# Context keys moved behind the causal attention, dense queries and keys in the last cross attention, weighted norms in two passes

## Chip, cores and metric

The kernel runs on one core of a Trainium2 chip. The metric is device time in microseconds (us) of one execution, the median of several.

## What is computed

Two decoder layers on x of shape (4, 512, 128), with a context of (4, 77, 64). Everything is float32. Cut to its blocks:

```python
# layer 0
x = x + token_mix(layernorm(x))                    # shift by half the sequence, norm, k, v, scan, output
y = ln(layernorm(x), ln1_g, ln1_b)                 # "LN1", weighted
y = y + mha(y, y, a1, causal=True)                 # 16 heads of 32; softmax first, then a strict upper mask
y = ln(y, ln2_g, ln2_b)                            # "LN2", weighted
x = x + y + mha(y, ctx, a2, causal=False)          # 77 context tokens, mlp of 512 in each mha
x = x + float8_mlp(layernorm(x))
# layer 1
x = x + gated_linear_attention(layernorm(x))       # 16 heads of 8, "gla"
qh = (layernorm(x) @ Wq + bq)                      # last cross attention, "xa": 16 heads of 8
kh, vh = (layernorm(ctx) @ Wk + bk), (layernorm(ctx) @ Wv + bv)
x = x + softmax(qh @ kh.T / sqrt(8)) @ vh @ Wo + bo
x = x + mixture_of_8_experts(layernorm(x))         # "moe", two of them for each token
```

## The kernel before

Two batches are in flight at a time and two passes do all four. A batch (`b`, `it`) has three streams of work: `m` for what takes the whole batch (the context's keys and values, the causal attention, the gated linear attention) and one for each half of 256 tokens (norms, cross attentions, mlps). Tokens lie on partitions for norms (tiles of 128x128), and TensorE turns them to feature-major for the projections.

The order in which each engine works is planned when the program is built. `batch_parts` lists the parts of a batch: a stream, a tag, an engine, a cost in us (from the table `PLAN`, by the part's name), what it comes after, and which PSUM banks it opens ("one" bank or a "pair" of the eight). `schedule` takes them one by one, greedily: of all parts whose predecessors are planned and whose banks can be had, that which can start first, in each stream in the order written. The result, `ORDER`, fixes each engine's instruction queue; at run time semaphores hold each part until its inputs are there. Two parts are exclusive (`ALONE`): only one batch at a time is in the causal attention, and one in the gated linear attention.

The places that the change touches:

- **Context keys and values**, tags `ck_xa` and `ck_a2` (TensorE lines 744 and 745, ScalarE 1204 to 1210, GpSimd 1862). In each batch's stream `m` they come first, ahead of the causal attention's projections (lines 755, 761). For each of the two cross attentions, 4 matmuls 64x128x77 give the keys, one the values; ScalarE copies them out, for `xa` with four instructions that add the bias; GpSimd adds the values' bias.
- **Padded heads of xa.** The heads of `xa` have 8 features, but are laid out as if they had 32: `wq["xa"]` and `wk["xa"]` are 512 columns wide, zeros but for 8 of each 32 (memsets at line 1819, loads with strides). So a half's queries are two parts of two matmuls of 128x256 (`quarters`, line 896), copied out with bias and scale by four instructions (line 1343) to `wide_q`. `spread_keys` (line 1858, GpSimd) multiplies the keys with a mask into `xk_wide`, so that the scores of four heads are one matmul of 128x308 (line 927).
- **The weighted norms LN1 and LN2.** VectorE takes statistics (1607, 1611, 1618), GpSimd raises the variance to -1/2 (line 1905), VectorE writes the normed tile (line 1623, two tensor_scalars), then multiplies by the weights (1629) and adds the offset (1631), both as 128x256 instructions, with a wait after each, and takes the statistics of the result for the norm that follows.
- **Loads.** SyncE issues nearly all; ScalarE's queue issues those of the context's weights (group `w_ctx`) after GpSimd's memsets ("zeroed"). The front starts with the group `w_mix`.

GpSimd's spread of the a2 keys (`keys_a2`) comes in the order behind the last scaling of the causal attention's probabilities. For the first batch, the preparation of later weights (`prep`, `prep_w`) follows its causal attention, and the second batch's causal attention waits for it.

## Time and profile before

| | us |
|---|---|
| median of 3 runs | 1008.6 (1006.43 to 1010.68) |
| the profiled execution's own time | 1008.97 |
| its span, first to last instruction | 1007.2 |
| TensorE busy | 864.3 |
| VectorE busy | 728.7 |
| ScalarE busy | 593.2 |
| GpSimd busy | 440.1 |
| mean granted TensorE clock, share of full speed | 0.928 |

PE is TensorE's matmuls, PEld its weight loads, DVE VectorE, ACT ScalarE, POOL GpSimd, SP SyncE. L744 is line 744 of the kernel. The trace records a float32 matmul as two instructions, so that 4 matmuls stand as x8. A timeline's bracket gives the idle time of the engine before the group and what ended it. A run has these stages: 0 to 65 us the first front (loads, token mix, first norms), to about 165 the first batch's causal attention, to about 250 the second's, to about 350 the a2 cross attention and the mlps, to 417 the gated linear attention, to about 510 the last cross attention and the experts; then the second pass, whose front runs from about 510 to 556 us, beside the end of the first.

### The profile page before, as it was taken

To read this page: it belongs to the slowest core of one execution; us is meant where nothing else is said; L and a number is where in the kernel's file an instruction comes from. 1 tells how busy PE (TensorE), PEld (TensorE's weight loads), DVE (VectorE), ACT (ScalarE), POOL (GpSimd) and SP (SyncE) were. 2 spreads that over 40 slices of the span, in tenths; PEclk is the share of its full clock that TensorE was granted. 3 is DMA by queue.
4 is the path that set the end of the run, shared out by engine and by line. 5 is a ranking of instruction groups with operands and counts; after the bars stand their busy time and mean duration, and the time that the engine had idled before them with its cause. 6 is when DMAs were issued, how large, how long until landed. Compare 5 with 4: busy or idle time off the path is not lost.

```text
span 1007.2 us, 17173 instructions
## 1 busy us (share of the span) xinstructions
PE 864.3 (86%) x6266; PEld 576.3 (57%) x6266; DVE 728.7 (72%) x1704; ACT 593.2 (59%) x1218; POOL 440.1 (44%) x457
## 2 busy tenths in 40 slices
PE   1759997989899879888998989899898998879997
PEld 0524555556767733467774445565675784346785
DVE  3756887688786568887647788787778656879752
ACT  1434894878465654365634478689655565446662
POOL 4332566466344215634223355665635321473420
PEclk9968998989999999899977899899899999989996
DMA  6510000000000000000000000000000000000000
GB/s 98 133 31 0 2 2 1 1 1 2 2 1 2 1 1 0 1 1 1 7 1 16 1 1 2 1 1 2 1 1 1 2 2 1 0 0 1 2 1 21
DMA packets 33645, 8.69 MB, mean 9 GB/s; under 512 B 23555, under 2 KB 33179, under 8 KB 33563
## 3 DMA queue, kind: packets, MB, share of 16 engines
q1 hardware_dynamic: 27840, 7.23, 3.4%
q10 hardware_dynamic: 5723, 0.37, 0.4%
q8 instruction: 51, 0.84, 0.4%
q14 instruction: 31, 0.25, 0.1%
HBM read 6.55 MB, written 1.05 MB: 8 GB/s over the span
## 4 chain that ended last, share of the span: by engine, by line
PE 46%; DVE 32%; ACT 9%; issue 7%; POOL 5%; DMA 1%; SPq 1%; DVEq 0%; POOLq 0%; ACTq 0%
PE psum L896 5%; PE psum L770 5%; PE psum L908 5%; PE psum L778 5%; DVE scratch L1623 4%; DVE nmax L1480 4%; PE psum L927 4%; PE psum L934 3%; ACT room_p L1234 3%; DVE stat L1607 3%; PE psum L755 3%; DVE wide_k L1577 2%; PE psum L1068 2%; DVE scratch L1653 2%; DVE sm L1648 2%
## 5 line engine op out<-in xcount | busy, mean ns | idle before, releaser
L1868 POOL TENSOR_TENSOR room_p<-room_p,rrec 128x1024 f32<-128x1024 f32 (+3 forms) x128 | 159.1, 1254 | 130.8 <-DVE rrec L1484 130.0
L1234 ACT ACTIVATE room_p<-psum,nmax 128x512 f32<-128x512 f32 x256 | 173.0, 700 | 31.7 <-DVE nmax L1480 31.3
L1480 DVE TENSOR_REDUCE nmax<-psum 128x2 f32<-128x1024 f32 x128 | 154.1, 1211 | 17.9 <-PE psum L770 17.7
L1905 POOL TENSOR_TENSOR rstd<-var_eps,minus_half 128x2 f32<-128x2 f32 x96 | 67.4, 702 | 224.0 <-DVE var_eps L1618 212.5
L770 PE MATMUL psum<-wide_k,wide_q 32*128 32x512 f32 x512 | 111.3, 670 | 25.3 <-ACT room_p L1234 15.4
L1923 POOL TENSOR_TENSOR scratch<-scratch,sm 128x616 f32<-128x616 f32 x64 | 77.3, 1215 | 95.9 <-DVE sm L1659 95.9
L778 PEld LDWEIGHTS psum<-ident,room_p 128*128 128x128 f32 x640 | 74.8, 149 | 51.2 <-POOL room_p L1868 24.6
L1359 ACT ACTIVATE wide_v<-psum 77x1024 f32<-77x1024 f32 x64 | 64.7, 1017 | 55.6 <-PE psum L934 55.4
L778 PE MATMUL psum<-ident,room_p 128*128 128x128 f32 x640 | 91.2, 292 | 6.5 <-POOL room_p L1868 4.8
L927 PE MATMUL psum<-wide_k,wide_q 128*128 128x308 f32 x256 | 79.1, 440 | 4.5 <-issue 2.4
L934 PE MATMUL psum<-ident,scratch 128*77 128x128 f32 x512 | 69.3, 280 | 4.0 <-DVE scratch L1653 3.4
L770 PEld LDWEIGHTS psum<-wide_k,wide_q 32*128 32x128 f32 x512 | 36.0, 190 | 63.0 <-ACT room_p L1234 32.2
L888 PE MATMUL psum<-ident,scratch 128*128 128x128 f32 x160 | 35.6, 320 | 38.2 <-DVE scratch L1623 38.1
L934 PEld LDWEIGHTS psum<-ident,scratch 128*77 128x77 f32 x512 | 59.3, 151 | 15.8 <-issue 7.6
L1363 ACT ACTIVATE scratch<-scratch 128x616 f32<-128x616 f32 x64 | 45.7, 714 | 34.4 <-DVE scratch L1653 33.8
L1648 DVE TENSOR_REDUCE sm<-psum 128x8 f32<-128x616 f32 x64 | 49.8, 779 | 19.6 <-PE psum L927 19.5
L1892 POOL TENSOR_TENSOR wide_v<-wide_k,wide_q 128x512 f32<-128x512 f32 x32 | 42.3, 1344 | 46.4 <-DVE wide_k L1577 46.2
L927 PEld LDWEIGHTS psum<-wide_k,wide_q 128*128 128x128 f32 x256 | 45.0, 190 | 23.3 <-issue 9.9
L1234 ACT ACTIVATION_READ_ACCUMULATOR room_p<-psum,nmax 128x1 f32 x256 | 56.2, 220 | 0.0
L888 PEld LDWEIGHTS psum<-ident,scratch 128*128 128x128 f32 x160 | 19.4, 155 | 59.8 <-DVE scratch L1623 48.6
L1653 DVE TENSOR_TENSOR scratch<-psum,sm 128x616 f32<-128x616 f32 x64 | 51.2, 800 | 2.2
L1657 DVE TENSOR_REDUCE sm<-scratch 128x8 f32<-128x616 f32 x64 | 49.8, 778 | 0.8 <-ACT scratch L1363 0.8
(262 smaller groups left out, 1785.4 us busy)
## 6 DMA issues: line engine op xcount, KB each, us to landing
...
```

The lines of the kernel that those rows point to most:

```text
L770: mk = mm(ps[:, k, :], wide_q[b][r, m, tok(i)], wide_k[b][r, m, :], start=True, stop=True)
L778: m = pe.transpose(ps[:, tok(g)], p_ring[:, n % P_RING, g, tok(j)], ident[:, :])
L927: m = mm(ps[:, k, 0:HG * CK], wide_q[b][:, f, tok(i)], xk_wide[b][:, f].rearrange("p h t -> p (h t)"), start=True, stop=True)
L934: m = pe.transpose(ps[0:CK, k // 4, (k % 4) * P:(k % 4 + 1) * P], xp(b, h, n)[:, k, :], ident[:, :])
L1234: ins = A(p_ring[:, n % P_RING, g, :], ps[:, k, :], ACT.Exp, bias=nmax[b][:, n % 2, g:g + 1], accum_out=rsum[b][:, n % 2, g:g + 1])
L1359: A(xpT(b, h), ps[0:CK].rearrange("p n (h s) -> p (n h) s", h=4), ACT.Copy).then_inc(*free)
L1480: V.tensor_reduce(nmax[b][:, n % 2, 2 * p:2 * p + 2], ps, AX_X, ALU.max, negate=True).then_inc(*by("row_max", n, p))
L1648: V.tensor_reduce(top, s4, AX_X, ALU.max).then_inc(*step())
L1653: V.tensor_tensor(xp(b, h, n).rearrange("p (n h) t -> p n h t", n=2), s4, last(top, CK), ALU.subtract).then_inc(*free)
L1868: G.tensor_tensor(part_p, part_p, last(rrec[b][:, n % 2, 2 * p:2 * p + 2], T - (n % NT) * P), ALU.mult).then_inc(*by("p_scaled", n, p))
L1905: return G.tensor_tensor(dst, src, minus_half[0:src.shape[0], :].to_broadcast([src.shape[0], n]), ALU.pow).then_inc(*by(*tell))
L1923: G.tensor_tensor(xp(b, h, n), xp(b, h, n), last(sm[b][:, 2 * h + n % 2, 2, :], CK), ALU.mult).then_inc(*by("xprobs", t, h, n))
```

## The change

Everything of `ck_xa` and `ck_a2` moves from ahead of the causal attention to behind it, in each engine's stream and in the plan; `keys_a2` now also comes after `ck_a2`. Queries and keys of `xa` lose their padding: 128 columns in place of 512, one matmul and one ScalarE instruction for a half's queries and for a batch's keys; the spread on GpSimd now takes one tile of keys 16 times under another mask, and the scores use the same tile of queries for all heads. The memsets and loads follow. The weighted norms become two passes of scalar_tensor_tensor on tiles of 128x128: (x - mean) * weight, a part of its own (`ln1_pre`, `ln2_pre`) without a wait for GpSimd, then times the reciprocal deviation plus the offset. All costs in `PLAN` are new, and a second table, `LEAN`, adds between -1 and 1 us to a part's start where the planner compares candidates (not to the start that it then books). `TABLES` names two more parts for the activation table's cost. The values' weights stay padded.

```diff
...
+LEAN = {
+    "a1.d.dve": -0.7, "a1.e.act": 0.67, "a1.g.0.pool": -0.39, "a1.g.1.pool": -0.88, "a1.g.2.pool": -0.91,
...
+    "xa_q.act": -0.63, "xa_q.pe": -0.57, "y_a1.pool": 0.83, "y_a2.pool": -0.61, "y_b1.pool": 0.4,
...
         at = chain(h, ("mixed", h), (("mix_scan", h), "dve"), ("pe", 0.5, ("one", "mixed", h)), ("dve", 1.3), ("pool", 1.03))
-        at = chain(h, ("ln1_norm", h), at, ("dve", 2.2), ("pool", 1.03))
+        part(h, ("ln1_pre", h), "dve", 0.5, (("mixed", h), "dve"))
+        at = chain(h, ("ln1_norm", h), at, ("dve", 1.5), ("pool", 0.7))
         at = normed(h, "a1_norm", LN_A1, at, 0.95)
...
         part(h, ("y_xa", h), "pool", 0.7, (("xa_norm", h), "dve"))
-        at = quarters(h, "xa_q", at, "act", 0.85, "q_xa")
+        at = chain(h, ("xa_q", h), at, ("pe", 0.45, ("one", "q_xa", h)), ("act", 0.4))
         at = cross("xa", h, at)
...
             part("m", ("a1", "o", v), "dve", 0.3, (("a1", "v", v), "pe"))
+    for t in ("xa", "a2"):
+        part("m", "ck_" + t, "pe", 1.1 if t == "xa" else 1.8, ("ctx_norm", "act"), (("in_norm", 1), "act"), opens=[(("pair", "CK", t), ("ck_" + t, "act"))])
+        part("m", "ck_" + t, "act", 0.8 if t == "xa" else 0.95, ("ck_" + t, "pe"))
+        if t == "xa":
+            part("m", "ck_xa", "pool", 1.3, ("ck_xa", "act"))
     if first:
...
         chain("m", "prep_w", ("prep_c", "dve"), ("pe", 1.5, ("one", "w1"), ("one", "w2"), ("one", "wr")), ("act", 1.6))
-    part("m", "keys_a2", "pool", 2.3, (("a1", "g", A1_STEPS - 1, 1), "pool"))
+    part("m", "keys_a2", "pool", 2.3, (("a1", "g", A1_STEPS - 1, 1), "pool"), ("ck_a2", "act"))
     for h in both:
...
             behind = sum(at[k] for k in at if k[0] == b)
-            if best is None or (start, behind) < best[0:2]:
-                best = (start, behind, key, fit[1])
+            turn = start + LEAN.get(plan_name(tag, e), 0.0)
+            if best is None or (turn, behind) < best[0:2]:
+                best = (turn, behind, key, fit[1], start)
         if best is None:
             break
-        start, _, key, names = best
+        _, _, key, names, start = best
         b, stream, e = key
...
                         yield "a1", "v", n - 3
+
+                for t, n in (("xa", 0), ("a2", 1)):
+                    need("w_ctx")
+                    pe.wait_ge(*emptied("CT"))
+                    pe.wait_ge(*emptied("T", LN_IN, 1))
+                    ps, full = room("CK", t)
+                    if t == "xa":
+                        mm(ps[:, 0, 0:CK], wk[t][:, :], ctx_fm[b][:, n, :], start=True, stop=True)
+                    else:
+                        for m_ in range(NM):
+                            mm(ps[:, 0, m_ * CK:(m_ + 1) * CK], fl(wk[t])[:, tok(m_)], ctx_fm[b][:, n, :], start=True, stop=True)
+                    mm(ps[0:CK, 1, :], ctx_fm[b][:, n, :], fl(wv[t]), start=True, stop=True).then_inc(*full)
+                    yield "ck_" + t
...
                             f = 2 * hf + k
-                            m = mm(ps[:, k, 0:HG * CK], wide_q[b][:, f, tok(i)], xk_wide[b][:, f].rearrange("p h t -> p (h t)"), start=True, stop=True)
+                            m = mm(ps[:, k, 0:HG * CK], wide_q[b][:, 0 if t == "xa" else f, tok(i)], xk_wide[b][:, f].rearrange("p h t -> p (h t)"), start=True, stop=True)
                         m.then_inc(*full)
...
-                    for j in range(2):
-                        pe.wait_ge(*emptied("q_" + t, h, j))
+                    if t == "xa":
+                        pe.wait_ge(*emptied("q_xa", h))
+                    else:
+                        for j in range(2):
+                            pe.wait_ge(*emptied("q_a2", h, j))
                     pe.wait_ge(*at("keys_spread", t))
...
                 pe.wait_ge(*emptied("T", LN_XA, h))
-                yield from quarters("xa_q", "q_xa", fl(wq["xa"]))
+                ps, full = room("q_xa", h)
+                mm(ps[:, 0:TH], wq["xa"][:, :], fm1_h[b][h], start=True, stop=True).then_inc(*full)
+                yield "xa_q", h
                 yield from cross("xa")
...
             sp.wait_ge(sem("zeroed"), 1)
-            load("w_xa", wq["xa"][:, :, 0:DS], a["L1_xattn_Wq"].rearrange("c (h d) -> c h d", d=DS))
+            load("w_xa", wq["xa"][:, :], a["L1_xattn_Wq"])
+            load("w_xa", xa_bq[:, :], col(a["L1_xattn_bq"]))
             load("w_xa", row["xa_bo"], a["L1_xattn_bo"].partition_broadcast(P))
                 r = slice(DH * g, DH * g + DS)
-                load("w_xa", xa_bq[r, :], a["L1_xattn_bq"].rearrange("(m g d) -> g d m", g=HG, d=DS)[g])
                 load("w_xa", wo["xa"][r, :, :], a["L1_xattn_Wo"].rearrange("(m g d) c -> g d m c", g=HG, d=DS)[g])
...
             act.wait_ge(sem("zeroed"), 1)
-            for w, src in ((wk, "Wk"), (wv, "Wv")):
-                load_on(act, "w_ctx", w["xa"][:, :, 0:DS], a["L1_xattn_" + src].rearrange("c (h d) -> c h d", d=DS))
+            load_on(act, "w_ctx", wk["xa"][:, :], a["L1_xattn_Wk"])
+            load_on(act, "w_ctx", wv["xa"][:, :, 0:DS], a["L1_xattn_Wv"].rearrange("c (h d) -> c h d", d=DS))
             load_on(act, "w_ctx", xa_bv[:, :, 0:DS], a["L1_xattn_bv"].rearrange("(h d) -> h d", d=DS).partition_broadcast(CK))
-            for g in range(HG):
-                load_on(act, "w_ctx", xa_bk[DH * g:DH * g + DS, :], a["L1_xattn_bk"].rearrange("(m g d) -> g d m", g=HG, d=DS)[g])
+            load_on(act, "w_ctx", xa_bk[:, :], col(a["L1_xattn_bk"]))
             for w, src in ((wk, "wk"), (wv, "wv")):
...
                             yield "a1", "x", n, p
+
+                act.wait_ge(*filled("CK", "xa"))
+                ps, free = held("CK", "xa")
+                A(xk["xa"][b], ps[:, 0, 0:CK], ACT.Identity, bias=xa_bk[:, 0:1])
+                A(xv["xa"][b], ps[0:CK, 1, :], ACT.Copy).then_inc(*free)
+                yield "ck_xa"
+                act.wait_ge(*filled("CK", "a2"))
+                ps, free = held("CK", "a2")
+                A(f2(xk["a2"][b]), ps[:, 0, 0:NM * CK], ACT.Copy)
+                A(xv["a2"][b], ps[0:CK, 1, :], ACT.Copy).then_inc(*free)
+                yield "ck_a2"
...
                 act.wait_ge(sem("xa_col"), 1)
-                yield from queries("xa")
+                act.wait_ge(*filled("q_xa", h))
+                ps, free = held("q_xa", h)
+                A(wide_q[b][:, 0, half(h)], ps[:, 0:TH], ACT.Identity, bias=xa_bq[:, 0:1], scale=DS ** -0.5).then_inc(*free)
+                yield "xa_q", h
                 yield from cross("xa")
...
-                def affine_rows(ln, g_row, b_row):
-
-                    dve.wait_ge(*at("normed", ln, h))
-                    V.tensor_tensor(y_n, normed, bc(g_row, 2), ALU.mult).then_inc(*step())
-                    dve.wait_ge(*stepped())
-                    V.tensor_tensor(y_n, y_n, bc(b_row, 2), ALU.add).then_inc(*step())
+                def centre_rows(ln, src, g_row):
+
+                    for n in range(2):
+                        ins = V.scalar_tensor_tensor(y_n[:, n, :], src[:, n, :], mean_var[:, n, 0:1], g_row, ALU.subtract, ALU.mult)
+                    ins.then_inc(*by("centred", ln, h))
+
+                def scale_rows(ln, b_row):
+
+                    dve.wait_ge(*at("rstd", ln, h))
+                    dve.wait_ge(*at("centred", ln, h))
+                    for n in range(2):
+                        ins = V.scalar_tensor_tensor(y_n[:, n, :], y_n[:, n, :], rstd[b][h][:, n:n + 1], b_row, ALU.mult, ALU.add)
+                    ins.then_inc(*step())
                     dve.wait_ge(*stepped())
...
                 yield "mixed", h
-                norm(LN_LN1, x_n)
-                affine_rows(LN_LN1, row["ln1_g"], row["ln1_b"])
+                centre_rows(LN_LN1, x_n, row["ln1_g"])
+                yield "ln1_pre", h
+                scale_rows(LN_LN1, row["ln1_b"])
                 stats(LN_A1, y_n)
...
-            for t in (wk["xa"], wv["xa"], xa_bk, xa_bv, wq["xa"], wo["xa"], xa_bq):
+            for t in (wv["xa"], xa_bv, wo["xa"]):
                 ins = G.memset(t[tuple([slice(None)] * len(t.shape))], 0.0)
...
                     pool.wait_ge(*emptied("CK", t))
-                    own = head_rows[:, :].unsqueeze(2).to_broadcast([P, HG, CK]).unsqueeze(1).to_broadcast([P, NM, HG, CK])
-                    G.tensor_tensor(xk_wide[b], xk[t][b].unsqueeze(2).to_broadcast([P, NM, HG, CK]), own, ALU.mult).then_inc(*by("keys_spread", t))
-
-                need("w_ctx")
-                pool.wait_ge(*emptied("CK", "xa"))
-                G.tensor_tensor(xv["xa"][b], xv["xa"][b], fl(xa_bv), ALU.add).then_inc(*by("xv_biased"))
-                yield "ck_xa"
+                    if t == "xa":
+                        G.tensor_tensor(xk_wide[b].rearrange("p f h t -> p (f h) t"), bc(xk[t][b], H), last(hb[:, :, 0], CK), ALU.mult).then_inc(*by("keys_spread", t))
+                    else:
+                        own = head_rows[:, :].unsqueeze(2).to_broadcast([P, HG, CK]).unsqueeze(1).to_broadcast([P, NM, HG, CK])
+                        G.tensor_tensor(xk_wide[b], xk[t][b].unsqueeze(2).to_broadcast([P, NM, HG, CK]), own, ALU.mult).then_inc(*by("keys_spread", t))
+
                 for n in range(A1_STEPS):
                         yield "a1", "g", n, p
+                need("w_ctx")
+                pool.wait_ge(*emptied("CK", "xa"))
+                G.tensor_tensor(xv["xa"][b], xv["xa"][b], fl(xa_bv), ALU.add).then_inc(*by("xv_biased"))
+                yield "ck_xa"
                 if (b, it) == (0, 0):
...
```

## Rows read from the trace of the kernel before

**Rows 1.** The page, part 1: busy us (share) and instructions of each engine.
```profile
PE 864.3 (86%) x6266; PEld 576.3 (57%) x6266; DVE 728.7 (72%) x1704; ACT 593.2 (59%) x1218; POOL 440.1 (44%) x457
```

**Rows 2.** Part 2 of the page: TensorE's busy tenths in 40 equal slices.
```profile
PE   1759997989899879888998989899898998879997
```

**Rows 3.** Windows: busy PE, PEld, DVE, ACT, POOL; granted clock, DMA share, GB/s.
```profile
0.00:90.00 90.00, 49.30 (x182) 26.39 (x182) 50.30 (x163) 25.20 (x54) 30.76 (x63) 0.89 0.38 73
38.00:65.00 27.00, 10.69 (x51) 6.07 (x50) 22.59 (x76) 9.20 (x21) 11.53 (x16) 0.67 0.21 40
160.00:170.00 10.00, 6.44 (x45) 3.86 (x43) 9.02 (x21) 3.64 (x10) 5.28 (x6) 1.00 0.00 1
252.00:300.00 48.00, 43.11 (x347) 33.48 (x345) 37.96 (x90) 26.31 (x40) 20.72 (x23) 0.96 0.00 1
420.00:480.00 60.00, 53.95 (x471) 40.95 (x473) 48.44 (x104) 34.18 (x55) 24.38 (x25) 0.98 0.00 1
480.00:510.00 30.00, 29.08 (x214) 23.78 (x210) 17.84 (x81) 15.34 (x33) 7.37 (x11) 0.97 0.02 6
535.00:565.00 30.00, 26.78 (x84) 14.88 (x85) 26.98 (x93) 10.66 (x23) 12.85 (x17) 0.72 0.00 1
```

**Rows 4.** Groups by form, xa's queries: busy, mean ns, idle before.
```profile
L896 PE MATMUL psum<-scratch,wq_xa 128*128 128x256 f32 x64 | 20.6, 475 | 0.0
...
L1343 ACT ACTIVATE wide_q<-psum,xa_bq 128x256 f32<-128x256 f32 x32 | 13.3, 468 | 8.4 <-PE psum L896 8.4
```

**Rows 5.** Timeline of TensorE: start, length, line, form, count, idle before.
```profile
417.26 5.33 PE L896 MATMUL psum<-scratch,wq_xa 128*128 128x256 f32 x12
...
424.27 2.24 PE L927 MATMUL psum<-wide_k,wide_q 128*128 128x308 f32 x8
```

**Rows 6.** Timeline of VectorE at 423 us.
```profile
423.15 0.42 DVE L1638 TENSOR_TENSOR x<-psum,x 128x256 f32<-128x256 f32 x1 [2.42 <-PE psum L908]
```

**Rows 7.** Timeline of GpSimd: the spread of the xa keys.
```profile
410.44 2.70 POOL L1858 TENSOR_TENSOR wide_k<-xk_xa,head_rows 128x1232 f32<-128x1232 f32 x1
```

**Rows 8.** Groups of instructions by form, the context's xa keys.
```profile
L744 PE MATMUL psum<-ctx_fm,wk_xa 64*128 64x77 f32 x32 | 4.5, 279 | 0.0
...
L1204 ACT ACTIVATE xk_xa<-psum,xa_bk 128x77 f32<-128x77 f32 x16 | 3.8, 319 | 7.9 <-PE psum L745 7.9
```

**Rows 9.** Chain of waits, first front: start, us, what.
```profile
35.50 1.04 PE psum L744 x8
...
38.88 0.27 ACT scratch L1387
```

**Rows 10.** Timeline of TensorE, second front.
```profile
536.63 1.11 PE L744 MATMUL psum<-ctx_fm,wk_xa 64*128 64x77 f32 x8
```

**Rows 11.** Windows of line 744 alone, then of line 745 alone, whole span.
```profile
0.00:1007.00 1007.00, 9.47 (x64) 8.69 (x64) 0.93 0.04 9
...
0.00:1007.00 1007.00, 9.05 (x16) 1.88 (x16) 0.93 0.04 9
```

**Rows 12.** Timeline of VectorE in the first front: LN1 of two halves.
```profile
47.60 0.60 DVE L1623 TENSOR_SCALAR scratch<-x,mv,rstd 128x128 f32<-128x128 f32 x2
...
49.15 0.49 DVE L1607 BATCH_NORM_STATS2 stat<-y 128x6 f32<-128x128 f32 x2
...
57.25 0.83 DVE L1629 TENSOR_TENSOR y<-scratch,rows 128x256 f32<-128x256 f32 x1
```

**Rows 13.** Lines 1556 and 1629: duration ns min/median/max, first and last start, form.
```profile
L1556 DVE SCALAR_TENSOR_TENSOR wide_o<-wide_o x4: 685/838/992, 366.7 to 869.1; 128x512 f32<-128x512 f32 x4
...
L1629 DVE TENSOR_TENSOR y<-scratch,rows x16: 424/426/826, 48.2 to 759.5; 128x256 f32<-128x256 f32 x16
```

**Rows 14.** Chain of waits, the loads ahead of the first instruction.
```profile
8.33 7.32 DMA rows<-in_L_xattn_ln_b_dram
```

**Rows 15.** Timeline of TensorE, first filling of the causal attention.
```profile
91.15 3.42 PE L770 MATMUL psum<-wide_k,wide_q 32*128 32x512 f32 x8 [1.48 <-ACT room_p L1234]
95.17 3.50 PE L778 MATMUL psum<-ident,room_p 128*128 128x128 f32 x16 [0.60 <-POOL room_p L1868]
```

139 lines of the change are left out of this document (66 added, 73 removed), and 39 rows, old and new, of tables (LEAN, PLAN).

## The prediction

> **What bounds the kernel now.** I read the page first. TensorE is busy 864.3 us of the 1007.2 us span, 86%, VectorE 72%, the others less [rows 1]; the forty slices show it near empty in the first, half idle in the third, and at 8 or 9 tenths almost throughout from the fourth to the end [rows 2]. So there are two kinds of stretch. In a front (load, token mix, first norms) VectorE orders the work; behind it TensorE is the bound. The windows by stage say the same: from 38 to 65 us VectorE works 22.59 of 27 us and TensorE 10.69 at a granted clock of 0.67; from 480 to 510 us TensorE works 29.08 of 30 [rows 3]. TensorE's busy time up to 90 us is 49.3 us [rows 3], so behind it stand 815 us of work in 917 us: 102 us of idle time in the part that TensorE bounds. A microsecond of TensorE work removed there counts for a good part, work of ScalarE or GpSimd for little.
>
> **Dense queries of the last cross attention.** Today each half of each batch (8 in all) computes 512 padded columns: 4 matmuls of 128x256, which the trace records as two each (64 records, 20.6 us busy) and 4 ScalarE copies (32, 13.3 us) [rows 4]. The change leaves a quarter: it removes 15.4 us of TensorE and 10.0 us of ScalarE. What of it is on the path I read at 417 us. TensorE runs 6 such matmuls in 5.33 us, then the output projection of the other batch, two more, and only at 424.27 the first scores [rows 5]. VectorE is idle 2.42 us before 423.15, waiting for exactly that projection [rows 6], and from there works almost without a break to 448 us. If VectorE alone bounded the stage, a pass would gain those 2.4 us, 4.8 in the two passes; if TensorE did throughout, all 15.4. From 420 to 480 us TensorE has 53.95 of 60 us and VectorE 48.44, and the next 30 us are TensorE's [rows 3], which is nearer to the upper end: I take 11 us. The scores themselves, the spread of the keys (the same 1232 elements on GpSimd, 2.70 us, done at 413.14, 4 us before the queries' matmuls start [rows 7]) and the values stay as they are. If that cover were gone the spread would cost up to 2.7 us a pass.
>
> **Dense keys of the context.** One matmul and one ScalarE instruction in place of four: of 4.5 us on TensorE and 3.8 us on ScalarE a quarter stays [rows 8]. This goes together with the move.
>
> **Context keys and values behind the attention.** In the first front they stand on the path: TensorE 35.50 to 37.42 (the second batch's keys and values, the first row and a values' matmul of 0.88 us), ScalarE 37.44 to 38.88 copies them out, and only then the mixer's tanh starts [rows 9]. Without them the first batch's norm is copied out at 35.4 to 36.4, its projections take 1.1 us, and the tanh can start near 37 rather than at 38.88: 1.8 us earlier. The bounds are 1.2 us (what of it the second batch's later turn may give) and 3.4 us (the whole piece of the chain); I take 2. In the second front three such groups stand on TensorE at 519.4, 536.6 and 548.7 us: 2.0, 3.7 and 3.7 us, 9.3 us, because the clock granted there is 0.72 in the mean [rows 3]; the middle one's first matmuls are shown [rows 10]. VectorE is 26.98 of 30 us busy from 535 to 565 us [rows 3], so of these 9.3 us between nothing and all count; I take 3, the first group and a little more.
> The work does not vanish. Both lines hold 9.47 + 9.05 = 18.5 us of TensorE today [rows 11]; less three quarters of 4.5 they keep 15.2 us, now where its time is short: each batch's 3.8 us fall at the end of its causal attention, or inside the other batch's. There are gaps: from 160 to 170 us TensorE works 6.44 of 10 us, from 252 to 300 us 43.11 of 48 [rows 3]. A new wait comes too: the spread of the a2 keys on GpSimd waits for ScalarE's copy of them, and behind it in that engine's order stand the a2 probabilities and norms; a2's scores are some 15 us later, so I price it at nothing, at most 2.3 us a batch if the copy is late. For the whole landing the bounds are nothing and 15.2 us; two thirds in gaps leave 5 us, which I take.
>
> **Norms in two passes.** LN1 and LN2, 16 halves in all. Today: two tensor_scalars, a multiply and an add of 128x256, from 47.60 to 49.15: 1.55 us; where GpSimd works beside it, 56.63 to 58.98: 2.35 us, the multiply and the add 0.83 each and a wide pair before them [rows 12]. The change: two scalar_tensor_tensors before the reciprocal deviation is there, two behind it. The trace has none of 128 columns. A 128x512 one takes at least 685 ns and a 128x256 tensor_tensor 424 [rows 13], about 1.0 ns for a column, so 128 columns make 0.29 us; a pair overlaps by 0.09 as the statistics' pair does, 0.50 us, and with the gap 0.54. Both pairs: 1.08 us. A pair as fast as the statistics' (0.49 us) gives 0.94 together; one as slow as the tensor_scalars' (0.60) 1.26. So a half saves 0.29 to 0.61 us, I take 0.45, and what is left behind the GpSimd power falls from 1.55 to 0.54, since the first pass covers its wait. In each front 4 halves lie in a stretch that VectorE bounds, there with one slow one: 7.0 us today (1.55 + 1.56 + 2.35 + 1.55), 4.3 after: 2.7 a front, 5.4 (3.8 to 7). The 8 halves of LN2 stand in the middle, where TensorE is at nine tenths: 3.6 us of VectorE, of which I count 3 with the shorter chain (0 to 8).
> The Trainium skill speaks against this edit: "VectorE: DVE Perf Modes", section "The TRN2 errata", prices a VectorE instruction in SBUF at 58 cycles plus its columns, halved for a tensor_scalar in the two-port mode, which an instruction with two tensors doesn't get. By it the old form is an estimated 0.91 us and the new 0.78, 0.13 us a half and 2 us in all, in place of 7. The trace's pair of tensor_scalars takes 0.60 us [rows 12], not the 0.25 that this gives, so I stay with the rows.
>
> **The rest.** Seven memsets become three and the loads have fewer and larger pieces. Hidden: the front starts with the mixer's load, which lands at 15.65 us, 7.32 us behind its issue [rows 14]; without that cover it would be worth 1 us either way. The table costs for the two preparation steps only steer the order.
> The order is the part that I can't price. All costs are new, and a lean of up to 1 us for each step now decides which comes next. Every engine's queue is rearranged through the run. Nothing in the trace says how much of the 102 us idle this takes or adds; a tenth of it is 10 us. I take nothing for it and widen the range by it on both sides.
>
> **The sum**, against the profiled execution's own 1008.97 us (span 1007.2, 1.8 outside it; the median shown is 1008.6): queries 11, first front 2 + 2.7, second front 3 + 2.7, LN2 3, less 5 for the landing: 19.4 us. 1008.97 - 19.4 = 989.6. I say 989 us. By the skill's price for the norms it would be some 5 us more.
>
> **Rivals.**
> 1. The new order closes gaps. For it: idle TensorE time of 102 us in a stretch that should have little, and shares of 64% to 97% between windows [rows 3]. Against: the same kind of greedy planner made both. A fifth of the idle time gone: 989 - 20 = 969 us.
> 2. The queries' gain is hidden: VectorE bounds the last cross attention, its maxima, differences and sums being almost seamless from 423 to 448 us, and a faster TensorE waits for it. 4.8 in place of 11, and the landing at 10 in place of 5: 989.6 + 6.2 + 5 = 1001 us. Against: TensorE at 29.08 of 30 us right behind.
> 3. Slower: the landing collides. A batch's context work takes a pair of PSUM banks and a turn of every engine just where the other batch's causal attention wants pairs for its scores: TensorE 3.8, ScalarE 0.8 + 1.0 and GpSimd's bias 1.3 us in a row, 6.9 us, and the pipeline of scores, maxima and probabilities has to fill again, which in its first filling leaves TensorE idle 1.48 + 0.60 = 2.1 us [rows 15]. 9.0 us a batch, 36 us for four. The price decides above 24.4 us (the 19.4 of the sum and the 5 already in it), 6.1 us a batch: 1008.97 - 24.4 + 36 = 1021 us. Against: ScalarE works only 3.6 of 10 us from 160 to 170 [rows 3], so the copies would be taken at once.
>
> **How the numbers follow.** Forecast 0.45 (its own range 979 to 998), order closes gaps 0.24, gain hidden 0.20, collision 0.11. The measurement tells about 0.5%, 5 us, from no change: faster is below 1003.6, slower above 1013.6. Faster: 0.45 + 0.24 + two thirds of 0.20 = 0.82; a third of the hidden case (0.07) and a third of the collision (0.04) make 0.11 the same; slower 0.07. The unknown bounds together (queries 4.8 to 15.4, landing 0 to 15.2, norms 3.8 to 15, order 10 or more either way) reach from 963 to 1006; that leaves out the far end of rival 1 and rival 3.
>
> **What would show it.** Queries' matmuls at 16 records and about 5 us; the first scores of the last attention 3 to 5 us behind the turned norm instead of 7; the causal attention's projections starting near 61 us instead of 65.3; no context matmul before them; the pairs of scalar_tensor_tensors at 0.50 us; TensorE's busy time near 845 us. If the span falls by more than TensorE's busy time and the fronts together, it is the order; if the idle time grows by what the busy time falls, rival 2. A wait of scores for a bank beside the context work is rival 3. The forecast is wrong if the norms' pairs take 0.8 us or if the first attention starts no earlier.

## The result, and the profile after

The changed kernel takes 947.96 us in the median of 4 runs (944.86 to 949.13); the kernel before, measured beside it, 1009.55 us (1006.43 to 1010.68). The ratio is 0.939, with a 95% interval of 0.936 to 0.942: 61.6 us faster, three times the 19.4 of the forecast, and below the range. The profiled execution has a span of 943.1 us against 1007.2, 64.1 us less, and a mean granted TensorE clock of 0.962 against 0.928. Over its nine executions the changed kernel's mean clock is 0.943 to 0.964; over those of the kernel before it is 0.924 to 0.936. Two executions, one of a second measurement of the changed kernel (below) and one of the kernel with doubled context work, were disturbed, took 1551 and 1364 us, and are left out of their medians.

The page after, part 1, TensorE's busy tenths from part 2, and the granted clock in the same slices; they answer [rows 1] and [rows 2]:

```profile
PE 825.2 (87%) x6194; PEld 543.0 (58%) x6194; DVE 717.5 (76%) x1704; ACT 575.4 (61%) x1180; POOL 439.3 (47%) x453
...
PE   1699997999999978789987999898999998877998
...
PEclk9889998999999999899986999998999999999998
```

TensorE's busy time falls by 39.1 us, not by the 18.8 that its removed work explains (15.4 of the queries, 3.4 of the context's keys), and its idle time falls by 25 (1007.2 - 864.3 = 142.9, 943.1 - 825.2 = 117.9). VectorE's falls by 11.2. One trace is not the last word on this: in a second traced execution of the same changed kernel (the repeat below) TensorE is busy 832.8 us at a mean clock of 0.954. So of the fall in TensorE's busy time 12.7 to 20.3 us are instructions that stayed and ran faster, depending on which of the two executions is taken. The third and fourth slice, 5 and 9 tenths before, are both at 9 now. Windows of the changed kernel at the same four places as in [rows 3]:

```profile
0.00:90.00 90.00, 58.22 (x280) 30.87 (x282) 61.68 (x190) 38.79 (x92) 41.62 (x67) 0.91 0.39 74
38.00:65.00 27.00, 21.99 (x62) 11.04 (x61) 22.63 (x76) 7.78 (x13) 11.46 (x16) 0.75 0.18 44
420.00:480.00 60.00, 58.02 (x483) 44.86 (x482) 42.60 (x147) 37.21 (x63) 19.90 (x23) 0.97 0.02 6
480.00:510.00 30.00, 21.72 (x100) 15.21 (x101) 25.18 (x94) 10.66 (x21) 11.35 (x16) 0.77 0.04 10
```

From 38 to 65 us TensorE works 21.99 us in place of 10.69, beside the same 22.6 of VectorE. What fills it stands in the timeline of TensorE (start, length, line, form, count, idle before):

```profile
46.24 0.69 PE L931 MATMUL psum<-ident,scratch 128*128 128x128 f32 x2 [3.42 <-DVE scratch L1667]
47.76 1.22 PE L951 MATMUL psum<-WoT,scratch 64*128 64x128 f32 x4 [0.83 <-DVE scratch L1751]
48.91 0.69 PE L931 MATMUL psum<-ident,scratch 128*128 128x128 f32 x2
49.96 1.22 PE L951 MATMUL psum<-WoT,scratch 64*128 64x128 f32 x4 [0.37 <-DVE scratch L1751]
51.11 6.05 PE L785 MATMUL psum<-scratch,wq_a 128*128 128x512 f32 x8
57.00 3.60 PE L785 MATMUL psum<-scratch,wk_a 128*128 128x512 f32 x8
```

The first batch's projections start at 51.1 us (65.3 before), while the second batch is still in its token mixing, and VectorE's first row maximum comes at 65.6 us (88.4 before). In the old kernel TensorE worked only those 10.69 of the 27 us from 38 to 65.

Cut at marks that every kernel has (the first and last row maximum of VectorE in each pass's two attentions, the first and last scan of the gated linear attention), the spans of the main kernels of this study divide as follows, in us. "Old" and "new order" are the orders of work, with the choice of PSUM banks, of the kernel before and of the changed one; the experiments are described below. Each column is one traced execution; the two traced executions of the changed kernel differ by 5.1 us in span.

| stage | before | edits without the move, old order | all edits, old order | old code, new order | changed | changed, context in front |
|---|---|---|---|---|---|---|
| to the first row maximum | 88.4 | 88.1 | 87.3 | 71.9 | 65.6 | 69.5 |
| both attentions | 155.7 | 153.7 | 156.6 | 169.4 | 160.8 | 166.6 |
| to the first scan | 130.9 | 129.9 | 137.5 | 118.7 | 118.0 | 116.7 |
| scans | 33.3 | 33.3 | 33.3 | 32.8 | 32.8 | 32.8 |
| rest of pass 1, front of pass 2 | 161.2 | 167.8 | 171.4 | 163.1 | 146.3 | 153.7 |
| both attentions | 154.5 | 154.2 | 157.9 | 167.6 | 157.1 | 164.4 |
| to the first scan | 132.5 | 130.1 | 135.4 | 121.4 | 119.5 | 118.1 |
| scans | 33.3 | 33.3 | 33.3 | 32.8 | 32.8 | 32.8 |
| to the end | 117.3 | 123.1 | 119.0 | 121.1 | 110.2 | 115.1 |
| span | 1007.2 | 1013.4 | 1031.7 | 998.9 | 943.1 | 969.8 |
| TensorE busy | 864.3 | 866.1 | 870.6 | 864.3 | 825.2 | 843.0 |
| mean granted clock | 0.928 | 0.914 | 0.910 | 0.936 | 0.962 | 0.942 |

### The profile page after: what moved, and what is told of

Same layout as the page of the kernel before. It is cut to its first block, busy times and chain, and to the rows that moved or that the text cites. A ratio compares the mean times of both kernels' runs of the same rounds, so it can differ in the third digit from the quotient of the medians.

```text
span 943.1 us, 17002 instructions
## 1 busy us (share of the span) xinstructions
PE 825.2 (87%) x6194; PEld 543.0 (58%) x6194; DVE 717.5 (76%) x1704; ACT 575.4 (61%) x1180; POOL 439.3 (47%) x453
## 4 chain that ended last, share of the span: by engine, by line
PE 50%; DVE 29%; ACT 9%; issue 7%; POOL 4%; SPq 1%; DMA 0%; DVEq 0%; POOLq 0%; ACTq 0%
PE psum L800 7%; PE psum L808 6%; PE psum L951 5%; PE psum L970 4%; DVE nmax L1524 4%; PE psum L939 4%; ACT room_p L1270 4%; DVE scratch L1704 3%; DVE sm L1699 3%; PE psum L977 3%; PE psum L821 3%; DVE wide_k L1621 2%; DVE stat L1651 2%; DVE sm L1708 2%; PE psum L785 2%
## 5 line engine op out<-in xcount | busy, mean ns | idle before, releaser
L1270 ACT ACTIVATE room_p<-psum,nmax 128x512 f32<-128x512 f32 x256 | 173.4, 705 | 14.5 <-DVE nmax L1524 14.3
L800 PE MATMUL psum<-wide_k,wide_q 32*128 32x512 f32 x512 | 106.8, 644 | 16.2 <-DVE scratch L1540 8.1
L808 PEld LDWEIGHTS psum<-ident,room_p 128*128 128x128 f32 x640 | 70.3, 143 | 47.1 <-issue 30.8
L808 PE MATMUL psum<-ident,room_p 128*128 128x128 f32 x640 | 86.4, 282 | 2.8 <-DVE room_p L1540 2.6
L977 PEld LDWEIGHTS psum<-ident,scratch 128*77 128x77 f32 x512 | 57.4, 148 | 20.1 <-POOL scratch L1979 13.6
L1279 ACT ACTIVATE scratch<-psum 128x512 f32<-128x512 f32 x64 | 35.2, 607 | 23.9 <-PE psum L808 23.7
```

The lines of the kernel that those rows point to most:

```text
L800: mk = mm(ps[:, k, :], wide_q[b][r, m, tok(i)], wide_k[b][r, m, :], start=True, stop=True)
L808: m = pe.transpose(ps[:, tok(g)], p_ring[:, n % P_RING, g, tok(j)], ident[:, :])
L977: m = pe.transpose(ps[0:CK, k // 4, (k % 4) * P:(k % 4 + 1) * P], xp(b, h, n)[:, k, :], ident[:, :])
L1270: ins = A(p_ring[:, n % P_RING, g, :], ps[:, k, :], ACT.Exp, bias=nmax[b][:, n % 2, g:g + 1], accum_out=rsum[b][:, n % 2, g:g + 1])
```

## Experiments: tables of costs, each with the other's code

The changed file has edits to the work, a new table of costs and a new table of leans. The simplest separation is to plan again with one of them exchanged.

```diff
-PLAN = {...new...}
-LEAN = {...}
+PLAN = {...as before...}
+LEAN = {}
```

> All three edits of the code, but the planner's costs of before and no lean. Theory A (most of the 62 us is the new order, by the new costs and leans; the edits themselves are worth about the 19 us that the prediction's sum gave them): 985 to 998 us. Theory B (the edits themselves opened the path, and the order only follows them): 950 to 962 us.

Measured 1059.65 us, ratio 1.049 (1.041 to 1.057).

The new costs alone:

```diff
-LEAN = {...}
+LEAN = {}
```

> All edits and the new costs, the lean table empty. Theory A, in the form that the lean does it: 975 to 1000 us. In the form that the costs do it: within 8 us of 948. Theory B: within 8 us of 948 too, so this run tells only which table it is, the run with the old costs tells A from B.

Measured 1063.43 us, ratio 1.053 (1.046 to 1.061).

The old code, planned with the new costs and leans:

```diff
-PLAN = {...as before...}
+PLAN = {...new...}
+LEAN = {...}
+turn = start + LEAN.get(plan_name(tag, e), 0.0)
```

> The code of before (padded heads, context in front, norms in four instructions) with the new costs and leans; GpSimd waits once more, for its own last product, ahead of the spread of the xa keys. Theory A: 960 to 975 us, 35 to 50 us faster than before. Theory B, or an order that only fits the edits: 1000 us or more.

Measured 1152.73 us, ratio 1.141 (1.133 to 1.148).

All three are slower than both kernels, by 50 to 143 us against the kernel before. The first two lie outside all the ranges that were expected of them, the third in that of an order that only fits the edits. So a plan from exchanged tables is not "the old order with the new code": each table yields a good order only with the list of parts that it belongs to. How sharp this is, one entry shows. Raised by a tenth of a microsecond, with everything else as in the changed kernel:

```diff
-"a1.e.act": 0.57
+"a1.e.act": 0.67
```

> The changed kernel, its order written anew by its own planner after one of its 130-odd cost entries is raised by a tenth of a microsecond (the evacuation of a turned block in the causal attention). About a sixth of the places in TensorE's list change, no instruction does. Theory that the table is a fitted point at which a particular order comes out, and that most of the order's gain is this fit: 960 to 1000 us. Theory that the gain lies in a general feature of the order (the early attention of the first batch) that survives: 945 to 955 us.

Measured 971.36 us, ratio 0.963 (0.959 to 0.967): 23 us given back.

```diff
-"xa_q.pe": 0.79
+"xa_q.pe": 0.89
```

> The same test with another entry: the cost of the last attention's query projection raised by a tenth of a microsecond, which changes about an eighth of the places in TensorE's list. Fitted point: 955 to 990 us. General feature: 945 to 955 us.

Measured 959.96 us, ratio 0.954 (0.947 to 0.961): 12 us given back. Both results lie in the range of the theory of a fitted point, not in that of a general feature. Yet both keep the early first attention (first row maximum at 63.4 and 65.0 us) and most of the gain, and lose elsewhere. So 12 to 23 us of the gain hang on the exact sequence; how much of the rest is a general feature of the order, these two runs don't tell.

## Experiments: the edits in the old order, the old code in the new order

To hold the order fixed I wrote each engine's sequence and the choice of PSUM banks of one kernel into the other, part by part; only parts that an edit creates or removes differ. First the dense queries and keys and the two-pass norms in the order of before, the context still in front:

```diff
-ORDER, SLOTS, TIMES = schedule(LANE_OFFSET)
+ORDER, SLOTS, TIMES = replay(translated(), before_order()[1])
```

> The order of every engine's queue and the PSUM banks are those of the kernel before, replayed and not planned anew; the code has dense queries, dense keys and norms in two passes, the context work still in front. The prediction's own terms for these edits: 11 + 5.4 + 3 = 19 us, so 990 us. Theory A (order makes the rest): 985 to 998 us. Theory B (the edits alone make more than the sum said): under 975 us.

Measured 1012.88 us, ratio 1.002 (0.995 to 1.010), above both theories. Nothing is gained. By the forecast's count TensorE has 18.8 us less to do, and it is nevertheless busy 866.1 us against 864.3: the removed work is made up for by a slower clock, whose mean is 0.914 to 0.921 in the four executions of this kernel and 0.925 to 0.933 in those of the kernel before beside them. The timeline of TensorE in this kernel says where the queries' gain goes, at the last cross attention of the second pass:

```profile
898.98 1.33 PE L1533 MATMUL psum<-scratch,wq_xa 128*128 128x256 f32 x4
902.74 1.24 PE L1401 MATMUL psum<-gla_wo,scratch 128*128 128x128 f32 x8 [2.43 <-DVE scratch L2089]
...
911.55 0.59 PE L1533 MATMUL psum<-scratch,wq_xa 128*128 128x256 f32 x2
914.04 2.31 PE L1420 MATMUL psum<-wide_k,wide_q 128*128 128x308 f32 x8 [1.90 <-ACT wide_q L1916]
...
920.82 1.10 PE L1427 MATMUL psum<-ident,scratch 128*77 128x128 f32 x8 [0.93 <-POOL scratch L2431]
```

and the same place in the kernel before:

```profile
898.83 5.27 PE L896 MATMUL psum<-scratch,wq_xa 128*128 128x256 f32 x12
903.94 1.05 PE L908 MATMUL psum<-gla_wo,scratch 128*128 128x128 f32 x8
...
920.79 1.10 PE L934 MATMUL psum<-ident,scratch 128*77 128x128 f32 x8
```

The 5.27 us of queries became 1.33 us and a wait of 2.43 us for VectorE; further waits of 1.90 us for ScalarE and 0.93 us for GpSimd follow, and from 921 to 975 us all engines of the two kernels start the same instructions at the same times, to within 0.03 us. Then, 55 us later, in work that is the same in both (first with the edits, then the kernel before):

```profile
974.54 0.48 PE L1564 MATMUL psum<-moe_b,scratch 8*128 8x128 f32 x2
974.95 1.73 PE L1566 MATMUL psum<-moe_w,wide_q 128*128 128x128 f32 x8
...
977.03 2.07 PE L1558 MATMUL psum<-scratch,expert_rows 8*128 8x256 f32 x4
```

```profile
974.52 0.48 PE L1066 MATMUL psum<-moe_b,scratch 8*128 8x128 f32 x2
974.93 1.16 PE L1068 MATMUL psum<-moe_w,wide_q 128*128 128x128 f32 x8
...
976.24 1.12 PE L1060 MATMUL psum<-scratch,expert_rows 8*128 8x256 f32 x4
```

The four-record product of expert rows takes 2.07 us in place of 1.12. In the windows of the two kernels from 972 to 988 us the granted clock is 0.61 with the edits and 1.00 without (columns as in [rows 3]):

```profile
972.00:988.00 16.00, 15.94 (x62) 12.42 (x61) 5.62 (x23) 4.12 (x7) 1.38 (x2) 0.61 0.00 0
```

```profile
972.00:988.00 16.00, 15.60 (x89) 11.87 (x87) 8.03 (x35) 9.33 (x16) 1.38 (x2) 1.00 0.03 9
```

TensorE had had no wait above 0.24 us since 939 us when the clock fell, so here it was dense work that came before the fall; in this traced execution the last stage is 5.8 us longer than before.

Now the move of the context's work as well, in the old order:

```diff
-replay(translated(), before_order()[1])
+replay(moved(translated()), before_order()[1])   # ck_xa, ck_a2, keys_a2 behind each batch's last "a1" entry
```

> As the run with the edits in place, but the context's keys and values are put behind each batch's last values of the causal attention in the queues of before. If the move is worth what the prediction said in the old order (5 us won in the fronts, 5 lost at the landing): within 5 us of the run in place. If the move is what opens the gain: 15 us or more below it. If the landing collides: 10 us or more above it.

Measured 1033.88 us, ratio 1.023 (1.016 to 1.030). The move costs 21 us there. The table puts 3 to 4 us of it in each pair of attentions and 5 to 8 in each stage behind them. The collision that the forecast's third rival describes, 9 us a batch, is not what the trace shows. The first batch's context work stands on TensorE right behind its attention, and the other batch's first scores start at 163.4 us, 0.6 later than with the context in front; the next ones wait 3.07 us for ScalarE in place of 1.75. Over the whole run the scores' waits for ScalarE grow from 13.6 to 14.5 us, and TensorE's waits for the normed tiles from 35.2 to 41.2. What makes up the 21 us is therefore open.

```profile
155.24 0.41 PE L1314 MATMUL psum<-ctx_fm,wk_xa 64*128 64x77 f32 x2 [0.50 <-DVE wide_o L2016]
155.50 1.02 PE L1318 MATMUL psum<-wv_xa,ctx_fm 64*77 64x512 f32 x2
156.36 1.01 PE L1317 MATMUL psum<-ctx_fm,wk_a 64*128 64x77 f32 x8
157.21 1.02 PE L1318 MATMUL psum<-wv_a,ctx_fm 64*77 64x512 f32 x2
...
163.49 2.74 PE L1266 MATMUL psum<-wide_k,wide_q 32*128 32x512 f32 x15
169.29 3.42 PE L1266 MATMUL psum<-wide_k,wide_q 32*128 32x512 f32 x8 [3.07 <-ACT room_p L1736]
```

And the old code in the order of the changed kernel, its context still in front:

```diff
-ORDER, SLOTS, TIMES = schedule(LANE_OFFSET)   # kernel before
+ORDER, SLOTS, TIMES = replay(translated(), after_order()[1])
```

> The code of before (padded heads, four-instruction norms, context ahead of the attention's projections) in the queue order and the banks of the changed kernel, replayed. Theory A: the order carries over, 965 to 985 us, 25 to 45 us below before. Theory C (order and edits fit only each other, as the planner's tables do): 1000 us or more.

Measured 999.25 us, ratio 0.990 (0.983 to 0.998), between the two theories. The new order alone gains 8 to 10 us. Its column in the table is the key to the result: the order buys 16.5 us before the first row maximum and 12.2 and 11.1 us in the stages before the scans, and pays 13.7 and 13.1 us in the two pairs of attentions, into which the second batch's front has been pushed. The edits then give back 8.6 and 10.5 us of what the attentions pay, and 16.8 and 10.9 us in the two stages behind the scans.

Together: the edits are worth nothing or less in the old order, 51 us in the new one (999.25 to 947.96).

## Experiments: one edit taken back at a time, in the new order

Queries back at their old TensorE and ScalarE work (the matmul and the copy four times):

```diff
+for _ in range(3):
+    mm(ps[:, 0:TH], wq["xa"][:, :], fm1_h[b][h], start=True, stop=True)
 mm(ps[:, 0:TH], wq["xa"][:, :], fm1_h[b][h], start=True, stop=True).then_inc(*full)
```

> The changed kernel in its own order, but the xa queries' matmul and its copy are each done four times (15.4 us of TensorE, 10 us of ScalarE back). If TensorE bounds that stage: 948 + 13 to 16 = 961 to 964 us. By the prediction's 11 us: 959. If VectorE hides it: 951 to 953 us.

Measured 970.23 us, ratio 0.960 (0.954 to 0.967): 22.3 us, more than any of the three theories had. The queries' own records take 15.5 us on TensorE in place of 5.4, 10.1 more, though they are as many records as took 20.6 us in the kernel before [rows 4]. TensorE's busy time as a whole is 847.4 us, 22.2 or 14.6 more than in the two traced executions of the changed kernel.

The same edit, in the old order, on the kernel with the edits in place:

> The kernel with dense queries and two-pass norms in the old order of work (1012.9 us), with the last attention's query projections and their copies done four times, about the TensorE work that the kernel before had. In the new order the same fourfold work costs 22 us. Theory that in the old order the removed work only becomes waits and half-clock time: 1008 to 1015 us, with TensorE's mean granted clock back near 0.925. Theory that the queries' gain is real there too and something else in the two edits loses as much: 1022 to 1035 us.

Measured 1018.66 us, ratio 1.011 (1.006 to 1.016), against 1.002 without it: 6 us by the medians and 9 by the ratios, at the edge of what the intervals tell apart, and between the two theories. The mean granted clock of its four executions is 0.916, 0.923, 0.928 and 0.927, against 0.914, 0.920, 0.921 and 0.920 without the added work: more work of TensorE, and a clock that is rather higher.

The four-instruction norms put back:

```diff
...
-V.scalar_tensor_tensor(y_n[:, n, :], src[:, n, :], mean_var[:, n, 0:1], g_row, ALU.subtract, ALU.mult)
+norm(ln, src)
+V.tensor_tensor(y_n, normed, bc(g_row, 2), ALU.mult)
+V.tensor_tensor(y_n, y_n, bc(b_row, 2), ALU.add)
```

> The changed kernel in its own order; only LN1 and LN2 are written in the old four instructions, at the place of the second pass, the first pass left empty. By the prediction's terms (5.4 + 3): 956 us. By the skill's price (2 us): 950. If the fitted order leans on these norms: over 960 us.

Measured 958.53 us, ratio 0.949 (0.942 to 0.955): 10.6 us. VectorE's busy time grows by 5.4 us. TensorE executes the same 6194 instructions and is busy 835.7 us, 10.5 or 2.9 more than in the two traced executions of the changed kernel. The mean clock is 0.950 to 0.952 in its four executions, where the changed kernel has 0.954 to 0.962 (0.943 to 0.964 with the repeat), so a part of the 10.6 us is probably clock; how large a part is not shown.

The context's keys and values in front again, everything else in its place:

```diff
+at = out.index((b, it, "m", ("a1_q", 0), "pe"))
+out[at:at] = [(b, it, "m", t, e) for t, e in (("ck_xa", "pe"), ("ck_xa", "act"), ("ck_xa", "pool"), ("ck_a2", "pe"), ("ck_a2", "act"))]
```

> The changed kernel (948 us) in its own order of work, with one thing put back: the context's key and value projections and the spreading of the last attention's keys stand in front of each batch's causal attention again instead of behind it. Theory that the place of this work is worth its full length on TensorE's path there (2 to 3 us a batch, two batches a pass, and the second batch's only half so): 953 to 960 us. Theory that it lies in room that TensorE has anyway before the first scores: 947 to 951 us. Theory that its new place costs (it lands between the attention and the output projection): below 945 us.

Measured 972.4 us, ratio 0.965 (0.961 to 0.969): 24 us. The timeline of TensorE in this kernel, between the token mixing and the first projections:

```profile
49.54 1.22 PE L1439 MATMUL psum<-WoT,scratch 64*128 64x128 f32 x4 [0.38 <-DVE scratch L2239]
50.55 0.55 PE L1272 MATMUL psum<-ctx_fm,wk_xa 64*128 64x77 f32 x2
50.90 1.91 PE L1276 MATMUL psum<-wv_xa,ctx_fm 64*77 64x512 f32 x2
52.61 1.82 PE L1275 MATMUL psum<-ctx_fm,wk_a 64*128 64x77 f32 x8
54.23 1.91 PE L1276 MATMUL psum<-wv_a,ctx_fm 64*77 64x512 f32 x2
56.06 5.08 PE L1286 MATMUL psum<-scratch,wq_a 128*128 128x512 f32 x8
```

The projections start at 56.06 instead of 51.11 us: 5 us on the path of the early attention, at the half clock. All TensorE instructions are the same as in the changed kernel, and they are busy 17.8 us longer (843.0 against 825.2) or 10.2 (against 832.8); idle time grows by 8.9 or 11.4. The mean clock is 0.935 to 0.942 in its four executions, below every one of the changed kernel's.

This kernel also splits the 51 us: from the old code in the new order (999.25) to here are 27 us for the dense queries, the dense keys and the norms, and from here to the changed kernel 24 us for the place of the context's work. The three edits taken back singly, 22.3, 10.6 and 24.4 us, make 57: in the new order they nearly add up.

What the same work costs at its new place:

```diff
 for t, n in (("xa", 0), ("a2", 1)):
...
     ps, full = room("CK", t)
+    for m_ in range(NM):
+        mm(ps[:, 0, m_ * CK:(m_ + 1) * CK], fl(wk["a2"])[:, tok(m_)], ctx_fm[b][:, n, :], start=True, stop=True)
+    mm(ps[0:CK, 1, :], ctx_fm[b][:, n, :], fl(wv[t]), start=True, stop=True)
```

> The changed kernel in its own order, with TensorE's context key and value projections carried out about twice at their new place behind the causal attention (the extra results are overwritten). They take 3 to 5 us more of TensorE in each of four batch passes. If what is put there is paid in full: 960 to 968 us. If it is hidden beside VectorE's last probabilities and the output projection: 947 to 951 us.

Measured 962.51 us, ratio 0.956 (0.952 to 0.960): 13 to 15 us, against the repeat on the same chip (949.9, below) and the first measurement, for context work that takes 13.9 us more on TensorE (27.0 against 13.1). Work at the landing place is therefore paid about in full. With the 24 us of the run before, the move is a gain because the work costs still more in front.

And the early first attention held back behind the second batch's front:

```diff
+last = order.index((1, 0, 1, ("a1_norm", 1), "act")) + 1
+held = [x for x in order[:last] if x[0:3] == (0, 0, "m")]
+order = [x for x in order[:last] if x[0:3] != (0, 0, "m")] + held + order[last:]
```

> The changed kernel in its own order, except that the first batch's attention (its projections and everything up to the point where the second batch's first norm before the attention is done) is issued only behind the second batch's front, as it stood in the kernel before. Theory that the early start of the first batch's attention is a large part of what the order gives: the first row maximum moves from 66 us to about 80 to 88 and the time to 960 to 970 us. Theory that the second batch's front is only pushed into the attention and the total of the first 230 us is the same: 946 to 952 us.

Measured 957.02 us, ratio 0.950 (0.948 to 0.953): 7 to 9 us, between the two theories. The first row maximum comes at 72.4 us, not at 80 to 88 as expected, so this takes back only a part of the early start.

## Experiments: idle TensorE and its clock

Taking back an edit lowers the mean clock. Does the clock fall because TensorE stands idle? Spare products of constants before each wait for the norms of the front, into the bank that is used next:

```diff
-pe.wait_ge(*at("normed", ln, h))
 ps, full = room("T", ln, h)
+if ln in (LN_SHIFT, LN_A1):
+    for _ in range(4):
+        mm(ps[:, 0:P], WshT[:, :], WshT[:, :], start=True, stop=True)
+pe.wait_ge(*at("normed", ln, h))
```

> The changed kernel in its own order; before each wait for the norms of the token shift and ahead of the causal attention TensorE carries out 4 small products of constants (128 columns each) into the bank that it is about to use. Theory that the clock falls near 43 to 66 and 504 to 524 us because TensorE stood idle before: less half-clock time there, and 940 to 948 us. Theory that the granted clock falls there for another reason: the same half-clock stretches, and 948 to 956 us.

Measured 953.88 us, ratio 0.946 (0.940 to 0.952): 6 us slower for 128 more records. In the profiled execution the clock of the first front rises (20 to 70 us: 0.90 against 0.83) and that of the second falls (470 to 530 us: 0.77 against 0.83). The mean clock of its four executions is 0.961 to 0.972, rather above that of the changed kernel, but the time lies in the range of the theory of another cause, so four products don't decide the question. With twelve, `range(12)` in place of `range(4)`:

> As the one with 4 products, with 12 in each place (some 2.6 us at the full clock, 5 at the half, 16 places in two passes, so up to 15 to 40 us where they are on the path). Theory of idle time as the cause: the granted clock of 40 to 66 us rises from about 0.8 to above 0.95 though the time is 950 to 975 us. Other cause: the granted clock there stays near 0.8, and the time is 965 to 990 us.

Measured 969.82 us, ratio 0.963 (0.957 to 0.968), at a mean clock of 0.977. Window of the second front in the changed kernel, and in the one with 12 products:

```profile
495.00:526.00 31.00, 24.98 (x72) 11.83 (x70) 26.18 (x81) 11.28 (x20) 12.03 (x17) 0.76 0.00 1
```

```profile
495.00:526.00 31.00, 28.49 (x209) 24.35 (x209) 22.75 (x82) 9.20 (x19) 10.68 (x15) 1.00 0.03 10
```

The granted clock goes from 0.76 to 1.00. That kernel's second front stands some 13 us later, and from 508 to 539 us its clock is 1.00 as well. In its first front the projections' first eight records take less:

```profile
59.38 0.71 PE L954 MATMUL psum<-WoT,scratch 64*128 64x128 f32 x4
60.71 3.67 PE L785 MATMUL psum<-scratch,wq_a 128*128 128x512 f32 x8 [0.63 <-issue]
```

3.67 us against 6.05. From 40 to 66 us the clock is 0.93 against 0.76: one half-clock stretch is left, behind waits of 2.65 and 1.08 us that the products did not fill. So it is TensorE's idle time that brings the half clock in the fronts. The products are 384 records, by an estimate 45 us (24 took 2.84 us, 0.118 each). TensorE's busy time grows by 32.9 us and its idle time falls by 10.2, which is the 22.7 us by which the span grew.

Then only where the trace shows idle time, beside a repeat of the changed kernel on the same chip. (The 0.12 us in the expectation is that of one record; a product is two records, so the 22 products fill 5.2 us.)

```diff
+spare = {(0, 0, LN_A1, 0): 22, (0, 0, LN_A1H, 0): 16, (1, 1, LN_SHIFT, 1): 10, (0, 1, LN_A1, 0): 3, (0, 1, LN_A1, 1): 5}
```

> The changed kernel in its own order, with spare products of constants (22, 16, 10, 3 and 5 of them, 128 columns each, 0.12 us apiece at the full clock) only in the five waits for a norm in which its trace shows TensorE idle for 3.4, 4.5, 2.6, 0.9 and 1.4 us. Theory that idle time brings the half clock there and that these places are covered: the projections behind the fronts take 3.7 us instead of 6.1 and 5.5, and the time falls by 4 to 8 us, to 940 to 945 us. Theory that such small changes only move the half-clock stretches to other places: 946 to 956 us, with as much half-clock time as before.

> The changed kernel unaltered, on the same chip as the one with products in its waits: 946 to 950 us, the ratio 0.936 to 0.942 again.

Measured 948.45 us, ratio 0.938 (0.935 to 0.941), and for the changed kernel 949.9 us, ratio 0.941 (0.937 to 0.946): the same, and not the 940 to 945 us of the theory. The mean clock is 0.964 to 0.972 in its six executions, 0.943 to 0.964 in five of the changed kernel, and in the traced pair TensorE's own work takes 7.8 us less and its idle time is 7.1 us less. The 112 added records take about 13 us, though, and eat it up. In the first front the clock rises (20 to 70 us: 0.97 against 0.83) and yet the projections' first eight records take 5.40 us, not the 3.7 that the theory had:

```profile
39.77 5.18 PE L931 MATMUL psum<-WshT 128*128 128x128 f32 x44
44.90 0.44 PE L934 MATMUL psum<-ident,scratch 128*128 128x128 f32 x2
...
49.26 5.40 PE L785 MATMUL psum<-scratch,wq_a 128*128 128x512 f32 x8
```

The 22 products take 5.18 us where the wait that they were meant for was 3.42, and no wait is left behind them, so some of them may have run when the norm was already there; that is not shown. In the second front (470 to 530 us) the clock hardly changes, 0.77 against 0.74. The clock of a stretch can be bought, here not at a profit.

## Why the forecast was wrong

**The step that failed is the order.** The forecast could "take nothing for it", with ten microseconds either way, and its rival of a new order that closes gaps was priced at 20 us and 969 us. The measured 947.96 is nearest to that rival and 21 us below it. The order's own gain was 8 to 10 us, so its size was within the ten. What failed is that it was put beside the edits as a term of its own, as if it added to them: the same edits that are worth nothing to -25 us in the old order are worth 51 us in the new one. A sum of terms read from the old trace supposes the old order, and in the old order the forecast of 989 would have been wrong the other way (1033.88). That the order's own size came out within the ten was luck: its parts are gains of 16.5, 12.2 and 11.1 us and losses of 13.7 and 13.1, none of which the forecast had.

Two sums of the forecast are off by themselves. Its unknown bounds together reach up to 1021 us, not 1006 (989.6 + 6.2 for the queries, 10.2 for the landing, 4.6 for the norms, 10 for the order). And two norm pairs at 0.49 us with their gaps make about 1.04 us, not 0.94, so the upper bound of a half's saving was 0.51 and not 0.61. Neither would have brought 948 into the range.

**Queries, 11 us.** In the new order 20 to 22 us, double. The details came as written: 16 records, 5.4 us.

```profile
L1083 PE MATMUL psum<-scratch,wq_xa x16: 379/380/627, 386.0 to 871.4; 128*128 128x256 f32 x16
```

(the source line's duration in ns, least, median and most). The first scores come behind the turned norm in 2.8 us ("3 to 5 us behind the turned norm instead of 7" in the forecast):

```profile
384.32 0.44 PE L931 MATMUL psum<-ident,scratch 128*128 128x128 f32 x2
385.95 0.67 PE L1083 MATMUL psum<-scratch,wq_xa 128*128 128x256 f32 x2 [1.20 <-issue]
...
387.54 2.24 PE L970 MATMUL psum<-wide_k,wide_q 128*128 128x308 f32 x8
```

The upper bound in the forecast was the removed 15.4 us of TensorE work. It was not a bound: queries that take 10.1 us more on TensorE cost 20 to 22 us of time, with more half clock and more waits in the rest. In the old order the hidden-gain rival holds, in the very form in which it was described (TensorE waits for VectorE), with 6 to 9 us left of the 11.

**Context, 2 + 3 us in the fronts and 5 paid at the landing: nothing in sum.** In the new order it is +24, in the old one -21. The front term was sized for an attention that starts when both batches' fronts are done, where VectorE covers most of that work. Once the attention starts under the second batch's front, the 5 us are on its path. The landing term was too small: 13 to 15 us in the new order for 13.9 us of work more, where "two thirds in gaps" was assumed. In the old order the sign of the collision rival came, with 21 us net; its mechanism, a wait of the scores beside the context work, is there with about 1 us and not with the 9 a batch that it was priced at.

**Norms, 5.4 + 3 us.** Measured 10.6 us together. The instruction costs were off: the pairs take 0.61 us, not 0.50, in VectorE's timeline of the first front, which answers [rows 12]:

```profile
41.11 0.61 DVE L1673 SCALAR_TENSOR_TENSOR y<-x,mv,rows 128x128 f32<-128x128 f32 x2
41.82 0.61 DVE L1681 SCALAR_TENSOR_TENSOR y<-y,rstd,rows 128x128 f32<-128x128 f32 x2
42.47 0.48 DVE L1651 BATCH_NORM_STATS2 stat<-y 128x6 f32<-128x128 f32 x2
```

GpSimd is not the reason: at 499.04 us, with GpSimd idle, a pair takes 0.61 us too. From the first pass to the statistics a half takes 1.36 us here (41.11 to 42.47), where 1.55 stood before, 0.19 less; over all 16 halves VectorE's busy time is 5.4 us less than with the norms put back, 0.34 a half where 0.45 was taken. So the instructions give less than the forecast had, and the time falls by more: the term came near partly by luck. TensorE's clock may make up a part of the difference. The estimate from the errata section (Trainium skill, "VectorE: DVE Perf Modes", "The TRN2 errata"), 0.13 us a half, is lower than the measured 0.34. One such instruction takes 0.35 to 0.51 us in the mean of its groups, where that rule's 58 cycles and 128 columns make an estimated 0.19.

**What the sum did not contain at all is the granted clock.** The forecast had TensorE's busy time near 845 us; it is 825.2 in one trace and 832.8 in another. Of its fall 18.8 us is work; the other 12.7 to 20.3 are instructions that stayed and run faster. The windows of [rows 3] had shown 0.67 and 0.72 in the two fronts, and the forecast used them only to read durations. The same term is half to two thirds of what taking back the context's place costs (10.2 of 21.6 or 17.8 of 26.7 us of span, by the trace it is compared with), and a third to three quarters for the norms (2.9 of 8.6 or 10.5 of 13.7). In the old order it works the other way: 18.8 us less work left TensorE's busy time where it was.

**Attention projections from 61 us** were forecast; they start at 51.1. The forecast's mechanism, an earlier turn of the norms in the order of before, gave little: with the edits in the old order they start at 64.90 us, with the context moved too at 63.55. The old code in the new order starts them at 58.30, as that order no longer waits for the second batch's front; with the dense keys, the queries and the norms it is 56.06, and without the context ahead of them 51.11.

```profile
64.90 7.43 PE L1248 MATMUL psum<-scratch,wq_a 128*128 128x512 f32 x14
```

```profile
58.30 5.18 PE L1246 MATMUL psum<-scratch,wq_a 128*128 128x512 f32 x8
```

(the first with the edits in the old order, the second with the old code in the new one).

What stays open: why the full length of the gain appears only with order and edits together can be told by stage, but not predicted from either part. The planner's order is one chosen point (12 to 23 us lost by a tenth of a microsecond in one of its entries), and the runs don't show which of its decisions are the costly ones. The order was always exchanged together with the choice of PSUM banks, and in the old order the queries, keys and norms only together, so neither pair is told apart. It is also open how much of the 12.7 to 20.3 us would have been lost if the clock alone had stayed as before: idle time and clock could not be moved apart without adding work.
